# The mixture's experts load each tile's expert number one tile ahead, instead of sixteen numbers at once

## The edit

The numbers are loaded one by one. `load(n)` loads the number of tile n: one TENSOR_LOAD of one value with its register operation and its check. Number 0 is loaded before the first product; number n+1 behind the gate and up product of tile n and ahead of the turn of tile n+1. A number is kept until the down product of its tile.

```diff
-                experts = []
+                def load(n):
+                    return nc.values_load_multi_w_load_instructions(
+                        m.expert[0:1, n:n + 1], engines=(mybir.EngineType.PE,), min_val=0, max_val=NE - 1)[1][0]
+
                 turn(0)
+                experts = {0: load(0)}
                 for n in range(TILES + 2):
-                    if n % GROUP == 0 and n < TILES:
-                        experts = experts[-2:] + list(nc.values_load_multi_w_load_instructions(
-                            m.expert[0:1, n:n + GROUP], engines=(mybir.EngineType.PE,), min_val=0, max_val=NE - 1)[1])
-                        head = n - len(experts) + GROUP
                     if n < TILES:
-                        gate_up_mm(n, experts[n - head])
+                        gate_up_mm(n, experts[n])
                     if n + 1 < TILES:
+                        experts[n + 1] = load(n + 1)
                         turn(n + 1)
                     if 1 <= n <= TILES:
                         turn_hidden(n - 1)
                     if n >= 2:
-                        down_mm(n - 2, experts[n - 2 - head])
+                        down_mm(n - 2, experts.pop(n - 2))
```

## What the kernel has to compute

```python
def _moe_forward(inputs, router_w, gate_w, up_w, down_w):
    x = inputs.reshape(-1, h)                       # h = 128
    router_logits = x @ router_w.T
    top_vals, top_idx = jax.lax.top_k(router_logits, TOP_K)      # 2 of 16
    weights = jax.nn.softmax(top_vals.astype(jnp.float32), axis=-1)
    combine = combine.at[jnp.arange(T)[:, None], top_idx].set(weights)
    def step(acc, ew):                              # one expert, F = 256
        wg, wu, wd, ce = ew
        hid = jax.nn.silu(x @ wg) * (x @ wu)
        y = hid @ wd
        return (acc + ce[:, None] * y, None)
    ...
```

## Where the time went without the edit

| | us |
|---|---|
| Time, median of 3 runs | 4431.47 (4424.26 to 4435.53) |
| Profiled execution, its own time | 4427.38 |
| Profiled execution, its span | 4425.6 |
| `moe_experts`: first to last gate and up product | 390.1 (1676.1 to 2066.2) |
| PE busy, whole span | 3569.1 (81%) |
| DVE busy, whole span | 3069.9 (69%) |

### Its profile

One profiled execution on the slowest core, in us unless ns is written; L12 is line 12 of the kernel. 1 busy time (PEld: TensorE's weight loads), 2 busy tenths in 40 slices (PEclk: granted clock), 3 DMA queues, 4 the chain that ended last, 5 costly groups with the idle time before them and its releaser, 6 DMA issues. The chain is left out here.

```text
span 4425.6 us, 133748 instructions
## 1 busy us (share of the span) xinstructions
PE 3569.1 (81%) x55247; PEld 2263.7 (51%) x55247; DVE 3069.9 (69%) x7658; ACT 1871.3 (42%) x4391; POOL 1101.2 (25%) x1955
## 2 busy tenths in 40 slices
PE   5999999997698406776468999998689999985398
PEld 1222222222366403443347788876377888765276
DVE  7777777764766522333678999997789999973643
ACT  1655656663344002223346655553366655542000
POOL 1000000000000572332026553332165443320000
PEclk6999999998799558998559999998599999995599
DMA  6022232200000211113100000000000000001000
GB/s 132 16 36 49 50 50 50 50 7 6 1 1 15 81 50 39 50 47 92 67 7 9 14 9 9 9 5 6 6 10 9 14 9 6 6 10 42 0 0 38
DMA packets 89311, 122.12 MB, mean 28 GB/s; under 512 B 16020, under 2 KB 59929, under 8 KB 88432
## 3 DMA queue, kind: packets, MB, share of 16 engines
q1 hardware_dynamic: 75632, 90.65, 8.5%
q0 software_dynamic: 13088, 23.06, 1.8%
HBM read 69.65 MB, written 45.04 MB: 26 GB/s over the span
## 5 line engine op out<-in xcount | busy, mean ns | idle before, releaser
L2055 ACT ACTIVATE s_E<-s_Y,s_M 128x9 f32<-128x9 f32 (+38 forms) x2048 | 656.5, 392 | 627.3 <-DVE s_M L1968 625.0
L343 DVE TENSOR_REDUCE half_max<-bm 128x1 f32<-128x512 f32 x1024 | 652.9, 685 | 221.8 <-PE bm L264 217.8
L1869 PE MATMUL g_x<-s_ik,s_iqm 128*32 128x1 f32 (+63 forms) x16384 | 673.5, 280 | 26.4 <-DVE g_o L1951 11.6
L455 ACT ACTIVATE E<-sc 128x1024 f32<-128x1024 f32 x512 | 521.3, 1025 | 349.5 <-PE sc L278 338.5
L1963 DVE SCALAR_TENSOR_TENSOR s_Y<-s_Y,g_x 128x9 f32<-128x9 f32 (+38 forms) x2048 | 578.1, 282 | 47.3 <-PE g_x L1869 1.4
L1881 PE MATMUL g_p<-mats,s_E 128*128 128x128 f32 x3072 | 449.1, 283 | 42.4 <-ACT s_E L2055 38.8
L264 PE MATMUL bm<-ks,qs 96*128 96x512 bf16 x1024 | 413.7, 406 | 73.4 <-DVE half_max L343 42.2
L1869 PEld LDWEIGHTS g_x<-s_ik,s_iqm 128*32 128x32 f32 x16384 | 392.1, 116 | 152.2 <-issue 75.4
L1881 PEld LDWEIGHTS g_p<-mats,s_E 128*128 128x128 f32 x3072 | 339.6, 144 | 110.1 <-ACT s_E L2055 66.3
L264 PEld LDWEIGHTS bm<-ks,qs 96*128 96x128 bf16 x1024 | 99.0, 97 | 545.5 <-DVE half_max L343 458.6
L1968 DVE TENSOR_REDUCE s_M<-s_Y 128x4 f32<-128x8 f32 (+56 forms) x512 | 351.0, 686 | 0.3
(11 more groups left out here) (352 smaller groups left out, 5455.1 us busy)
## 6 DMA issues: line engine op xcount, KB each, us to landing
d_parts<-parts SPq DMA_DIRECT2D x8, 1536.0 KB, 5.9
qs<-d_parts SPq DMA_DIRECT2D x96, 128.0 KB, 8.4
ks<-d_parts SPq DMA_DIRECT2D x96, 128.0 KB, 11.6
me_xg<-d_xs SPq DMA_DIRECT2D x144, 65.0 KB, 1.8
mc_yb<-d_ys SPq DMA_DIRECT2D x8, 1024.0 KB
resid<-in_x SPq DMA_DIRECT2D x8, 512.0 KB, 8.3
rden<-d_den POOLq DMA_DIRECT2D x16, 256.0 KB, 3.7
m_w_gu<-in_gate_up SPq DMA_DIRECT2D x1, 4096.0 KB, 12.3
```

The lines of the kernel that those rows point to most:

```text
L343: dve.tensor_reduce(half_max[n // SETS % 2][:, idx // 2, idx % 2:idx % 2 + 1], bm[n % 2][:, :], AX_X, ALU.max).then_inc(max_done, 1)
L455: act.activation(E[:, G % 2, h, :], sc[n % 2][:, :], ACT.Exp, scale=0.25).then_inc(exp_done, 1)
L1869: mm = pe.matmul(x_ps[u % 3][32 * b:32 * (b + 1), rho % 2, 0:n + 1], iqm[n // WINDOW % 2][:, b, x0:x0 + D, :], s.ik[:, b, rho, 0:n + 1], s ...
L2055: act.activation(E[:, m % 2, rho, 0:m + 1], Y[:, D * (m % YR) + rho, 1:2 + m], ACT.Exp, bias=M[:, D - 1 + D * m + rho:D + D * m + rho]).th ...
```

## Measured

Faster: a run takes 1.4% less time than it did.

| | before | after |
|---|---|---|
| Time, median of 5 runs | 4433.18 us (4424.26 to 4440.48) | 4370.28 us (4359.04 to 4374.82) |
| Ratio after / before | | 0.9856, 95% interval 0.9836 to 0.9876 |
| Profiled execution, span | 4425.6 | 4357.3 |
| First turn to first gate and up product | 6.05 | 0.96 |
| First to last gate and up product | 390.1 | 338.3 |

The kernel is faster by 62.9 us in the medians, and by 55 to 73 us by the interval. The forecast was 4373. In the stage itself the profile shows (6.05 - 0.96) + (390.1 - 338.3) = 56.9 us, where the forecast had 56.6. The two profiled spans differ by 68.3 us; of the rest, 3.1 lie ahead of the first turn and 8.3 behind the last product, where nothing was changed (see the second profile of the changed kernel).

A forecast was written before the change was run, and what follows sets the result against it. PE's ring of 2.34 us per tile, broken by nine loads of sixteen that pause PE and lower its clock, was taken as the bound. -52.3 - 4.3 + 0 = -56.6 us gave 4373 us, range 4362 to 4398.

The forecast's parts named there:

- The eight pauses with their slow tiles: At the eight inner loads of sixteen, PE's pause and the low-clock tiles after it go: -52.3 us, 6.5 each.
- the ring: Per tile: product, ACT's silu, DVE's gated product, DVE's copy of the turned tile, next product; period 2.34 us.
- The start: Ahead of the first product, one number is awaited instead of sixteen; fifteen times 0.287 us go: -4.3 us.
- The added loads: 143 one-value loads behind the products on PE's sequencer, each at or below 1.03 us and so hidden: cost 0.
- The limit, 1.38 us ahead of the turn: Behind the product, a load of up to 1.03 us plus 0.35 delays the next tile's turn without lengthening the period.
- the three ways to it: Limits on load length: sequencer idle time 1.15 us, turned tile for DVE's copy 1.03, PE's own matmuls about 1.0.
- The longer load: Rival: behind the product, a one-value load takes 1.107 to 1.294 us, outlasting its cover; 4384 to 4409 us; chance 0.18.
- The waiting load: Rival: the load behind the product begins only when the matmuls ahead end; period 3.5, 4540 us; chance 0.05.
- The clock: Rival: PE's clock stays low through the stage, period 3.29 us, 4508 us; chance 0.03.
- Nothing won: Rival: SP's own loads of sixteen give the pauses back, holding PE 6.5 us each; 4431 us; chance 0.02.
- SP's group: SP's load of sixteen row numbers, four tiles ahead, takes 5 us; its late fetch stays hidden from PE: 0.

The follow-up runs named there:

- the second profile of the changed kernel: The changed kernel run again without any edit, for another profile: 4380.31 us, ratio to before 0.9859.
- two behind: Against the changed kernel, each number loaded twice behind the gate and up product: 4365.70 us, ratio to before 0.9851.
- the run with three: Against the changed kernel, each number loaded three times behind the gate and up product: 4454.60 us, ratio to before 1.0034.
- four at once: Against the kernel before, four expert numbers loaded at once instead of sixteen, at the old place: 4386.46 us, ratio 0.9878.
- eight at once: Against the kernel before, eight expert numbers loaded at once instead of sixteen, at the old place: 4409.47 us, ratio 0.9946.
- eight buffers: Against the changed kernel: SP's row numbers one by one, DVE's copy ahead of its gated product, PE's turn ahead of its product, eight fetch buffers for six: 4266.72 us.

## Review

### Why the prediction was right

It lay inside its range, and the steps that carry the sum held. That the sum is so close (56.6 for 56.9 in the stage) is in part luck: 0.5 us too much on the pauses and 0.8 too little at the start nearly cancel.

- The eight pauses with their slow tiles: 52.3 us forecast, 390.1 - 338.3 = 51.8 measured. What is missing is at the start: the first four steps, at the low clock, took 13.1 us and not 12.6, since the clock rose a little later in the ring than before.
- The start: 4.3 forecast, 6.05 - 0.96 = 5.1 measured. Mis-sized was the load itself: I had taken fifteen checks away and left the load at 1.294 us; the first load of one took 0.493.
- The added loads: 0 forecast, 0 measured. The step that carried the risk was the argument that one value takes less than 1.03 us. It took 0.30 to 0.49, and even twice that was free (two behind). The limit, 1.38 us ahead of the turn, came out at 1.37 by the run with three, but by another of the three ways to it: PE's own matmuls ended last, and they need 0.90 us from the turn to the next product (0.91 with two behind), where the forecast had 0.77. That the two figures agree to 0.01 is chance, since the loads begin 0.11 us ahead of the product in the run with three and 0.02 behind its start in the changed kernel; what is shown is that 1.24 us are free and 1.90 are not.
- The rivals. The longer load: out by its length. The waiting load: out, it ran beside the product. The clock: out, 1.00 for 331 us with three of nine matmuls being turns. So what Part 4 of "TensorE: Matmul & The Clock Gate" in the Trainium skill says, that transposes don't count as busy in the same way, doesn't decide here. Nothing won: SP's group, put at 0 in the forecast, did take up to 0.5 us in one or two tiles of a run of the changed kernel, and not 6.5 in each.
- The page "DMA: Bandwidth & Descriptors" in the Trainium skill gives a floor of about 600 ns for a register load in its section on latency. Here loads of one and of four values took 0.30 and 0.33 us. The measurement decides: the loads here are shorter than that floor, on the side that favoured the forecast. The forecast also read too much into the figure: a floor says that a load takes at least so long, and can't show that it stays under 1.03.

Not explained is the rest between 56.9 us in the stage and 62.9 in the medians. The forecast lies within the interval of 55 to 73. The six ratios of kernels whose stage is within 2 us of the changed one (0.9851, 0.9856, 0.9859, 0.9859, 0.9865, 0.9877) give 54 to 66 us, most of them over 57. Whether some 4 us come from outside the stage the runs don't tell: two profiles of the one changed kernel differ by 24 us in the first layer alone.

### What to carry to other kernels

A load of many values into registers is one load and many checks on the engine's own sequencer, in which nothing else is issued. Look at that sequencer's rows, not at the engine's, for how long it idles in each turn of the loop, and split such a load until a piece fits into that idle time. How the pieces are placed matters less than their size. And read one undisturbed turn of the loop too: the ring through silu, gated product and copy cost more here (337.1 - 245.7 = 91 us) than the pauses that drew the eye (52 us).

### What the runs showed of the hardware

- A load into registers on PE took 0.30 us for one value, 0.33 for four, 0.59 for eight and 1.11 for sixteen, each ahead of the gate and up product. Directly behind its matmuls one value took 0.38 in the changed kernel and sixteen 1.21, but one value again 0.30 where each number was loaded twice or three times there; why is open. In the loads of sixteen each value's register operation and check added 0.29 us.
- It ran beside matmuls: in the tile shown the load went from 1713.9 to 1714.2, while the product's two ran from 1713.88 to 1715.00.
- TensorE's granted clock stayed at 1.00 (2.4 GHz) with PE at rest 0.4 us of every 2.3 (the changed kernel), 1.0 us of every 2.9 (three behind), and through single rests of up to 1.3 us (four at once). With eight at once it fell after three of eight rests of 2.4 to 2.6 us and after two of nine of 1.9 to 2.1 us, at once or up to a tile later; in the kernel before after each of the eight inner rests of over 5 us.
- PE issued the nine matmuls of a tile in 1.63 us when it never waited: seven starts 0.11 us apart and 0.86 us for the two of the gate and up product (eight buffers).
